# Spreading a batch's indirect DMAs: one per half slot of attention instead of three per two

**Profile.** How to read it: one execution, slowest core, us unless ns; L and a number is a source line. 1 busy time by engine, 2 the same in 40 slices (tenths; PEclk the granted TensorE clock), 3 DMA queues, 4 the chain that set the end, 5 groups by cost and what they waited for, 6 DMA issues and landing times.

```text
span 1251.2 us, 24785 instructions
## 1 busy us (share of the span) xinstructions
PE 1048.1 (84%) x8572; PEld 591.4 (47%) x8572; DVE 835.5 (67%) x1843; ACT 630.6 (50%) x1430; POOL 460.9 (37%) x679
## 2 busy tenths in 40 slices
PE   7799989898779999976898789975899787676995
PEld 3453433354325555542554345542565445455653
DVE  7488878788666767783566777783566557344574
ACT  4337767674355657633464457633455475223422
POOL 7561212232651113233515723233504643345131
PEclk9899999998889999986998899996989899687998
DMA  6743575111223542231444642231455564566531
GB/s 198 245 170 88 178 255 192 47 55 40 93 81 86 102 91 71 69 71 61 119 116 109 157 111 73 67 78 56 129 96 130 138 165 102 133 145 154 188 108 51
DMA packets 201014, 144.44 MB, mean 115 GB/s; under 512 B 122032, under 2 KB 177072, under 8 KB 200896
## 3 DMA queue, kind: packets, MB, share of 16 engines
q1 hardware_dynamic: 188512, 110.33, 33.8%
q0 software_dynamic: 10752, 29.37, 7.6%
q10 hardware_dynamic: 1632, 3.15, 0.8%
HBM read 52.46 MB, written 67.14 MB: 96 GB/s over the span
## 4 chain that ended last, share of the span: by engine, by line
PE 55%; DVE 18%; issue 8%; POOL 5%; another core or an unknown queue 4%; DMA 3%; ACT 3%; SPq 3%; DVEq 0%; ACTq 0%; POOLq 0%
PE bank L816 12%; PE bank L638 10%; PE bank L608 9%; PE bank L621 8%; DVE a_mx L1339 5%; PE bank L829 3%; DVE e_R L1633 2%; PE bank L611 2%; PE bank L668 2%; DMA a_pool<-outs,e_slot 2%; PE bank L772 2%; PE bank L722 2%; POOL rows L1133 1%; POOL a_pool L1141 1%
## 5 line engine op out<-in xcount | busy, mean ns | idle before, releaser
L1339 DVE TENSOR_REDUCE a_mx<-bank 128x1 f32<-128x512 f32 (+3 forms) x720 | 425.0, 619 | 236.8 <-PE bank L611 111.0
L1202 ACT ACTIVATE a_PT<-bank 128x512 f32<-128x512 f32 (+4 forms) x832 | 375.4, 496 | 223.4 <-PE bank L621 207.0
L621 PE MATMUL bank<-a_QS,a_KS 113*128 113x512 f16 (+4 forms) x832 | 280.6, 345 | 28.6 <-DVE a_mx L1339 18.2
L1091 POOL TENSOR_SCALAR_AFFINE_SELECT a_PT<-a_PT 128x256 f32<-128x256 f32 (+1 forms) x288 | 112.1, 395 | 501.3 <-ACT a_PT L1202 500.2
L608 PE MATMUL bank<-a_KS,a_QS 112*128 112x512 f16 (+4 forms) x832 | 268.4, 342 | 23.9 <-DVE a_mx L1339 12.1
L638 PE MATMUL bank<-a_PT,a_VG 128*17 128x512 f32 (+4 forms) x1664 | 193.0, 528 | 12.8 <-POOL a_PT L1091 9.4
L1285 ACT ACTIVATE e_tq<-bank 128x256 f32<-128x256 f32 x116 | 44.5, 384 | 216.6 <-PE bank L816 118.9
L1141 POOL DMA_INDIRECT a_pool<-outs,e_slot x112 | 109.1, 974 | 104.9 <-DVEq L1637 40.0
L608 PEld LDWEIGHTS bank<-a_KS,a_QS 112*128 112x128 f16 x832 | 81.4, 100 | 131.8 <-ACT a_PT L1202 51.0
L816 PE MATMUL bank<-e_xt,a_W 128*128 128x128 f16 x1584 | 123.9, 224 | 17.5 <-issue 7.6
L621 PEld LDWEIGHTS bank<-a_QS,a_KS 113*128 113x128 f16 x832 | 83.2, 101 | 97.2 <-DVE a_mx L1339 32.5
(11 more groups left out here) (182 smaller groups left out, 1389.4 us busy)
## 6 DMA issues: line engine op xcount, KB each, us to landing
outs<-e_ys SPq DMA_DIRECT2D x88, 256.0 KB
rows<-a_pool SPq DMA_DIRECT2D x48, 256.0 KB, 3.2
q_dram<-p_qk SPq DMA_DIRECT2D x16, 256.0 KB, 2.8
k_dram<-p_qk SPq DMA_DIRECT2D x16, 256.0 KB, 3.3
v_dram<-p_vs SPq DMA_DIRECT2D x8, 512.0 KB, 5.7
a_QS<-q_dram SPq DMA_DIRECT2D x64, 64.0 KB
a_KS<-k_dram SPq DMA_DIRECT2D x64, 64.0 KB
a_VG<-v_dram SPq DMA_DIRECT2D x16, 256.0 KB, 4.1
```

Source lines behind the costliest of these rows:

```text
L621: pe.matmul(ps[:, 0:(qc + 1) * CH - q0], KS[p][0:MR + 1, kt // NT, h % 2, kt % NT * P:kt % NT * P + P], QS[p][0:MR + 1, qc, h, q0 - qc * C ...
L1091: pool.affine_select(out=a, in_=a, compare_op=ALU.is_ge, fill=0.0, base=q0 - (kt * P - WIN), pattern=[[0, 2], [1, w]], channel_multiplier= ...
L1202: act.activation(PT[(G + i) % 2][:, h, 0:w], bank("ST", G, i, h)[:, 0:w], ACT.Exp)\
L1339: dve.tensor_reduce(mx[:, piece, t // NT, heads[0]:heads[0] + n, t % NT], bank("S", G, u)[:, 0:n * w].rearrange("p (h k) -> p h k", h=n), ...
```

**Starting point.**

| | before |
|---|---|
| timed runs | 1246.33 us median (1245.64 to 1254.26) |
| profiled execution's own time, its span | 1253.28 us, 1251.2 us |
| PE (TensorE matmul) busy | 1048.1 us (84%) |
| DVE (VectorE) busy | 835.5 us (67%) |
| ACT (ScalarE) busy | 630.6 us (50%) |
| POOL (GpSimd) busy | 460.9 us (37%) |
| scatters, L1133 | 112, 995 ns mean, first 319.9 us, last 1076.1 us |
| gathers, L1141 | 112, 974 ns mean, first 661.7 us, last 1210.3 us |
| causal masks, L1091 | 288, 395 ns mean |
| granted TensorE clock, mean | 0.92 of full speed |

**Reference program.**

```python
# x: 4 x 1024 x 256; attention with 16 heads of 16, causal, window of 64; then a mixture of experts
x = layernorm(x + attention(x))
scores = sigmoid(x @ router_w.T)
tidx, tw = top4 of 16 experts (limited to the best 2 of 4 expert groups), weights normed to sum 2.5
routed = sum over the 4 chosen experts e of tw[e] * (silu(x @ gate_w[e].T) * (x @ up_w[e].T)) @ down_w[e].T
shared = (silu(x @ sh_gate_w.T) * (x @ sh_up_w.T)) @ sh_down_w.T
out = layernorm(x + routed + shared)
```

**Patch.**

`steps_of` replaces the factor 2/3 in the plan: for the groups 0, 1 and 2 (g < 3) the n-th scatter or gather is put n half slots behind the first instead of n * 2 // 3. A batch has 32 scatters and 32 gathers, so each set takes 32 half slots instead of 21. `routed[g]` of these groups is 11 half slots later, and so are the expert work planned from it, and the last gathers and combines. Group 3 keeps the old spacing. No instruction is added or removed.

```diff
+def steps_of(g, n):
+
+    return n if g < B - 1 else n * 2 // 3
...
         for t in range(tiles_):
             for k in range(TOPK):
-                pool[q + 4 + (t * TOPK + k) * 2 // 3].append(("scatter", g, t, k))
-        routed[g] = q + 4 + tiles_ * TOPK * 2 // 3
+                pool[q + 4 + steps_of(g, t * TOPK + k)].append(("scatter", g, t, k))
+        routed[g] = q + 4 + steps_of(g, tiles_ * TOPK)
...
         for t in range(GROUPS[g][2]):
             for k in range(TOPK):
-                pool[at + (t * TOPK + k) * 2 // 3].append(("gather", g, t, k))
-            w = at + (t * TOPK + TOPK) * 2 // 3 + 3
+                pool[at + steps_of(g, t * TOPK + k)].append(("gather", g, t, k))
+            w = at + steps_of(g, t * TOPK + TOPK) + 3
             dve[w].append(("combine", g, t))
```

**After the run.** The edit saved 2.6% of the run time.

The kernel after takes 1214.95 us (median of four runs, 1212.17 to 1219.57), beside 1248.51 us for the kernel before in the same comparison: a ratio of 0.9741, 95% interval 0.9695 to 0.9786, so 33.6 us faster. 10 us had been forecast. A ratio here is made from all the runs of a comparison and can differ by up to 0.002 from the quotient of the two medians. The profiled execution has a span of 1217.5 us.

What follows compares the result with a forecast made beforehand. GpSimd was taken to bound attention while batch 0 is scattered. 5 us or less from spreading scatters and gathers and 6 us net from moved expert work, together about 10 us: 1246 - 10 = 1236 us, range 1220 to 1252.

Steps and rivals of the forecast that it cites:

- The step that failed: In attention, scatters in slots without masks: nothing waits for GpSimd there; gains counted only in some five slots per batch.
- the sum: Whole kernel: 5 us or less from scatters and gathers, 6 us net from expert work, together about 10 us.
- The pace of GpSimd in slots with masks: Attention, batch 0 scatters: GpSimd bounds slots of about 5.0 us; with two scatters something else does, 0.5 us saved each.
- The gathers: In attention: two batches of gathers win less than three of scatters, all together 5 us or less.
- The larger term of the sum: End of attention: about 11 group 2 jobs, roughly 14 us of TensorE, move into idle time behind it; 6 us net.
- The way to the other side: Behind attention: moved pairs delay group 3's routing and group 2's last store; about 1256 us; slower by over 1% 0.18.

**Why the prediction was right about the direction and wrong about the size and the reason.**

**The main cause.** The change wins 33.6 us (1248.51 to 1214.95 us, ratio 0.9741) because it packs the scatters that GpSimd issues in attention less densely, and, as it seems, the gathers. Where scatters follow each other in one unbroken row, a train, at full rate, the other engines stand still: before, 15 scatters of batch 1 leave every 1.27 us, and in 18 us of that VectorE works for 1.91 us, ScalarE for 1.68 us and TensorE for 7.25 us. The proof is the kernel before with nothing but 18 small GpSimd operations of 1.05 us put between the scatters of such trains: 1213.6 us beside 1244.47 us, ratio 0.9736. Its attention closes 35.1 us sooner, and all of that lies beside the trains of batches 1 and 2 (44.3 to 26.4 us and 43.5 to 26.4 us). With operations of 0.21 us in the same places the ratio was 0.9992. So neither the plan nor the load of GpSimd matters most, but how fast the DMAs follow each other: one per 1.76 us against one per 1.32 us. The change itself does not slow its trains, it shortens them from 15 to 10 scatters, and the same two stretches fell to 38.2 and 38.0 us.

**The step that failed: "the first half of a batch's scatters falls into slots without masks, where nothing waits for GpSimd".** No engine waits there for a result of GpSimd, and so these scatters were taken to cost nothing. Just there GpSimd runs freely, the train of 15 builds up, and 16.1 us of VectorE's waits for semaphore updates that the profile can put down to no instruction lie beside it. With scatters spread and all else equal the kernel took 1227.95 us beside 1248.31 us on the same chip: 20.4 us, where the sum had at most 5 us for scatters and gathers together.

**The pace of GpSimd in slots with masks.** That three scatters and two masks in a slot keep GpSimd busy throughout was read rightly. The 5.0 us were the longest of four such slots, the others took 4.3 to 4.5 us, and with two scatters a slot takes 3.2 us. That something else would then set the pace, so that only 0.5 us could be won in a slot, was wrong for batch 0: GpSimd still has no idle time there. But this is the small part: by the end of the stretch of batch 0 (the division at 501.95 us before) the kernel after was 5.5 us ahead, and one in which only the expert work had been moved was 5.6 us ahead there (a third kernel, whose plan up to there is that of the kernel after, was 9.4 us ahead, so single executions differ by 4 us). Putting about 1.05 us of GpSimd work back for every two indirect DMAs, 84.5 us in all, did not cost the gain; the ratio to before went from 0.9741 to 0.9493, as it also slowed the DMAs.

**The gathers.** The prediction gave them less than the scatters. With gathers alone spread the kernel took 1216.34 us beside 1239.38 us, ratio 0.982. Beside the gathers of batch 0 ScalarE waited 17.2 us without a known releaser before the change, and 6.5 us after. That the rate is the cause here too is likely but not shown: with GpSimd work put behind every second gather as well these waits were gone and that stretch of attention took 119.5 us instead of 125.7 us, but there the scatters had been slowed too, and no run slowed the gathers alone in an unchanged plan. And the rate of the scatters does not carry over: before, the gathers came only every 1.88 us on average, in rows of two to four, and the waits were there.

**The larger term of the sum, 6 us won by expert work that fills the idle time behind attention, was wrong in sign.** The work of group 2 did move, but only 7 TensorE jobs more than before lie behind attention (103 to 110 by the plan), not 11, since its jobs overran the end already. With this move alone the kernel took 1248.31 us beside 1239.38 us: 9 us lost. And the hole does not look like a lack of work: at 1022 to 1042 us, beside the 16 scatters of group 3, which the change leaves in a train, TensorE has 7.61 us busy at a clock of 0.71, as it had 8.35 us from 1057 to 1077 us before, while ScalarE waits 12.3 us without a known releaser. No run slowed this train. The stretch behind attention stayed at 217.0 us against 214.8 us.

**The way to the other side,** moved pairs that delay what stands behind attention, is not what was seen. The move alone did cost 9 us, but its trace has 215.4 us behind attention, 214.8 us before; where the 9 us were lost stays open.

What holds up the engines is open. It is not only late semaphores: beside the train TensorE paused up to 1.06 us between matmuls of one job, waiting for nothing that the profile shows. The Trainium skill, "SBUF — State Buffer", section "SBUF: two separate sides", says that among the engines' SBUF ports only the pair which VectorE and GpSimd share causes contention, and that TensorE and ScalarE never wait on anyone. By that rule a port conflict could hold up VectorE alone, and the others only through what they need from it; this trace shows no such chain for ScalarE, whose wait of 9.1 us the profile puts down to no instruction of VectorE, nor for those pauses of TensorE. The Trainium skill, "Perfetto Trace Analysis", section "DMA Instruction — SWDGE (GPSIMD)", says that the profile's end of such a DMA is the end of writing its descriptors, not of its data. No run here separates the writing of descriptors, the 128 rows moved and the completion updates, any of which could be what comes too fast. Nor was it tested whether other DMAs must be under way: the train of batch 0, at 1.32 us a scatter and with no expert work beside it, left VectorE 12.28 us of work in 22 us, and slowing it won about 2 us.

**What to carry to other kernels.**

A half slot in a plan is an order, not a time: an engine that waits for nothing in a stretch issues all that is planned there at once. Look for trains of indirect DMAs on GpSimd (starts 1.27 us apart here) and see what the other engines do beside them; several engines idle at once, with waits whose releaser the profile does not know, is the sign. If it is there, try slowing the train, by real work of GpSimd if there is any: 18 operations of 1 us, which made it one scatter per 1.76 us, won 2.6% here.

**What the hardware showed that was not expected.**

- Beside trains of 10 to 16 scatters, 1.27 to 1.32 us apart, VectorE, ScalarE and for the most part TensorE stood still, VectorE for up to 10.7 us at a time, and in batch 1 the stall outlasted the train by some 3 us. At 1.76 us each nothing of it was seen in batch 1. The train of batch 0 did much less (1.8 us of such waits).
- The granted TensorE clock falls with the stall: 0.63 beside the train of batch 1, 0.94 in the same place once it is slowed. It was 1.00 until 565 us and 0.50, the lower of its two levels, from 567 us on, after TensorE had been busy for 2.04 us of the 4 us from 561 to 565; at 587 us, 8 us after the stall, it was back at 1.00.
- More work on GpSimd (552.1 us busy in place of 465.7) made the kernel about 2.5% faster (ratios to before 0.9741 and 0.9493).
